# K and Q of the first self-attention with the tokens held stationary, and quarters of key/value units behind three turns

## The edit

K and Q are computed by `project`: the 64 tokens are stationary and 256 columns of weights stream past, where the weights were stationary and 64 tokens streamed. Each result (tokens x features, in two halves of the partitions) is copied out of PSUM and turned by two transposes on TensorE, K ahead of the projection of V and Q behind it. In `FILL`, quarters move from "soft1" and "ln3" to "ln1", "heads" and "rest", and one quarter each stands behind `turn_xn(2)` and `turn_xn(3)` under the new names "ln2b" and "ln3b". The lists that tie splits to units are as they were.

```diff
-FILL = [..., ("mix", 8), ("ln1", 0), ("heads", 0), ("soft1", 9), ("pv1", 3),
-        ("ln2", 10), ("route", 0), ("ffn1", 2), ("ffn2", 0), ("ffn3", 3), ("ffn4", 2), ("ln3", 8), ("q0", 5), ("rest", 50), ("last", 4)]
+FILL = [..., ("mix", 8), ("ln1", 1), ("heads", 3), ("soft1", 6), ("pv1", 3),
+        ("ln2", 9), ("ln2b", 1), ("route", 0), ("ffn1", 2), ("ffn2", 0), ("ffn3", 3), ("ffn4", 2), ("ln3", 5), ("ln3b", 1), ("q0", 5), ("rest", 51), ("last", 4)]
...
+        hk, hq = r1[:, 512:768], r1[:, 768:1024]
# TensorE
             turn_xn(1)
             fill("ln1")
             pe.wait_ge(s["xT_ready"], 1)
-            for i, n in ((I_WK, 3), (I_WQ, 4)):
+            for i, n in ((I_WK, 7), (I_WQ, 3)):
                 item(i)
-                w = slot(i).rearrange("p (k n) -> p k n", k=KC)
-                for c in range(KC):
-                    for kc in range(KC):
-                        mm = pe.matmul(ps[:, n, T * c:T * c + T], w[:, kc, P * c:P * c + P], xT[:, kc, :],
-                                       start=(kc == 0), stop=(kc == KC - 1))
-                mm.then_inc(s["item_used"], 1)
+                project(n, xT, slot(i).rearrange("p (k n) -> p k n", k=KC)).then_inc(s["item_used"], 1)
+
+            def turn_heads(src, ready, n, done):
+                pe.wait_ge(s[ready], 1)
+                for j in range(2):
+                    mm = pe.transpose(ps[:, n, P * j:P * j + P], src[:, P * j:P * j + P], ident)
+                mm.then_inc(s[done], 1)
+
+            turn_heads(hk, "hk_ready", 4, "hkT_psum")
             item(I_WV)
...
+            turn_heads(hq, "hq_ready", 5, "hqT_psum")
             fill("heads")
...
             fill("ln2")
             turn_xn(2)
+            fill("ln2b")
...
             fill("ln3")
             turn_xn(3)
+            fill("ln3b")
# VectorE
             dve.wait_ge(s["item_used"], I_WK + 1)
+            dve.tensor_copy(hk, ps[:, 7, 0:256]).then_inc(s["hk_ready"], 1)
+            dve.wait_ge(s["hkT_psum"], 1)
             for b in range(B):
-                kTp = ps[:, 3, 0:256].rearrange("p (c b k) -> p c b k", c=KC, b=B)[:, :, b, :]
+                kTp = ps[:, 4, 0:256].rearrange("p (j h b k) -> p h j b k", j=2, h=2, b=B)[:, :, :, b, :]
                 for c in range(KC):
-                    ins = dve.tensor_tensor(kbd[:, b, c, :, :], kTp[:, c, :].unsqueeze(1)...
+                    ins = dve.tensor_tensor(kbd[:, b, c, :, :], kTp[:, c // 2, c % 2, :].unsqueeze(1)...
...
             evac("ln2")
+            evac("ln2b")
...
             evac("ln3")
+            evac("ln3b")
# ScalarE
             act.wait_ge(s["item_used"], I_WQ + 1)
-            act.activation(qTs, ps[:, 4, 0:256].rearrange("p (c t) -> p c t", c=KC), ACT.Copy).then_inc(s["qT_sb"], 1)
+            act.activation(hq, ps[:, 3, 0:256], ACT.Copy).then_inc(s["hq_ready"], 1)
+            act.wait_ge(s["hqT_psum"], 1)
+            act.activation(qTs.rearrange("p (h j) t -> p h j t", h=2),
+                           ps[:, 5, 0:256].rearrange("p (j h t) -> p h j t", j=2, h=2), ACT.Copy).then_inc(s["qT_sb"], 1)
...
             evac("ln2")
             copy_xT(2)
+            evac("ln2b")
...
             evac("ln3")
             copy_xT(3)
+            evac("ln3b")
# GpSimd: evac("ln2b") behind evac("ln2"), evac("ln3b") behind evac("ln3")
```

More of the change, by code:

```diff
@@ L54 @@
 ITEMS = 34
-FILL = [("start", 4), ("start2", 4), ("start3", 4), ("quant", 4), ("quant2", 8), ("mix", 8), ("ln1", 0), ("heads", 0), ("soft1", 9), ("pv1", 3),
-        ("ln2", 10), ("route", 0), ("ffn1", 2), ("ffn2", 0), ("ffn3", 3), ("ffn4", 2), ("ln3", 8), ("q0", 5), ("rest", 50), ("last", 4)]
+FILL = [("start", 4), ("start2", 4), ("start3", 4), ("quant", 4), ("quant2", 8), ("mix", 8), ("ln1", 1), ("heads", 3), ("soft1", 6), ("pv1", 3),
+        ("ln2", 9), ("ln2b", 1), ("route", 0), ("ffn1", 2), ("ffn2", 0), ("ffn3", 3), ("ffn4", 2), ("ln3", 5), ("ln3b", 1), ("q0", 5), ("rest", 51), ("last", 4)]
 WARM = [("first", 14), ("norm4", 11), ("turn4", 3), ("soft2", 6), ("move", 1), ("norm5", 11), ("turn5", 3), ("rank", 2)]
@@ L81 @@
 xq_ready xqT_psum xqT_ready ctx_aff q2_ready mix_done x_new
-kbd_ready qT_sb vbd_zero vbd_ready s_done s_shift e_done pt_ready o_done ot_ready
+hk_ready hq_ready hkT_psum hqT_psum kbd_ready qT_sb vbd_zero vbd_ready s_done s_shift e_done pt_ready o_done ot_ready
 router_done lg_ready re_done gate_ready gateT_psum gateT_ready
@@ L778, in _ @@
             dve.wait_ge(s["item_used"], I_WK + 1)
+            dve.tensor_copy(hk, ps[:, 7, 0:256]).then_inc(s["hk_ready"], 1)
+            dve.wait_ge(s["hkT_psum"], 1)
             for b in range(B):
-                kTp = ps[:, 3, 0:256].rearrange("p (c b k) -> p c b k", c=KC, b=B)[:, :, b, :]
+                kTp = ps[:, 4, 0:256].rearrange("p (j h b k) -> p h j b k", j=2, h=2, b=B)[:, :, :, b, :]
                 for c in range(KC):
-                    ins = dve.tensor_tensor(kbd[:, b, c, :, :], kTp[:, c, :].unsqueeze(1).to_broadcast([P, HPC, S]),
+                    ins = dve.tensor_tensor(kbd[:, b, c, :, :], kTp[:, c // 2, c % 2, :].unsqueeze(1).to_broadcast([P, HPC, S]),
                                             hmask.unsqueeze(2).to_broadcast([P, HPC, S]), ALU.mult)
@@ L1209, in _ @@
             rsqrt_var(2)
-            for name in ("ln2", "route", "ffn1", "ffn2", "ffn3", "ffn4"):
+            for name in ("ln2", "ln2b", "route", "ffn1", "ffn2", "ffn3", "ffn4"):
                 evac(name)
```

## The computation

```python
x = x + xattn_quantised(layernorm(x), ctx)
x = x + self_attn(layernorm(x), w_q, w_k, w_v, w_o)       # 32 heads of 16
x = x + moe_ffn(layernorm(x), ...)                        # 16 experts, top 2, and a shared one
x = x + cross_attn(layernorm(x), ctx, Wq, Wk, Wv, Wo)     # 32 query heads, 8 key/value heads of 128
x = x + head_attn(layernorm(x), ...)
x = x + lora_ffn(layernorm(x), ...)

def self_attn(x, w_q, w_k, w_v, w_o):
    q, k, v = (heads(x @ w.T) for w in (w_q, w_k, w_v))
    attn = softmax(q @ k.T / 4)
    return (attn @ v) @ w_o.T
# of cross_attn, independent of the tokens:
k = rmsnorm((ctx @ Wk.T) per head); v = ctx @ Wv.T
```

## Baseline

| | |
|---|---|
| time, median of 2 runs | 262.61 us (261.52 to 263.71) |
| the profiled execution: its own time, its span | 262.34 us, 260.5 us |
| busy TensorE (PE), VectorE (DVE), ScalarE (ACT) | 244.8 us (94%), 113.3 us (43%), 108.8 us (42%) |
| granted TensorE clock, mean | 0.983 of full speed |
| quarters of units, L331 | 384 matmuls, 95.4 us busy |
| nine quarters behind the first scores, by the chain of waits | 43.00 us to 49.34 us |
| turns of a unit's keys, L340 | 64 of 128x128, 9.6 us busy |

### One profiled run, no edit

One profiled execution on the slowest core, in us unless ns is written; L12 is line 12 of the kernel. 1 busy time (PEld: TensorE's weight loads), 2 busy tenths in 40 slices (PEclk: granted clock), 3 DMA queues, 4 the chain that ended last, 5 costly groups with the idle time before them and its releaser, 6 DMA issues.

```text
span 260.5 us, 4537 instructions
## 1 busy us (share of the span) xinstructions
PE 244.8 (94%) x1802; PEld 165.4 (64%) x1806; DVE 113.3 (43%) x322; ACT 108.8 (42%) x292; POOL 29.4 (11%) x47
## 2 busy tenths in 40 slices
PE   8899999999998999599999999999999999998693
PEld 3677798877353657233788888757666667475451
DVE  2788843662852305424322210045444451346454
ACT  4688103847242135523697732255334340033110
POOL 1000000243010012113134410000000000100010
PEclk9999999999999999899999999999999999999898
DMA  6999939549689999089930001049974000000000
GB/s 204 340 414 421 411 96 351 245 146 402 181 346 425 423 420 423 42 331 396 429 137 0 0 4 40 3 169 420 437 286 172 30 3 0 3 1 3 5 0 20
DMA packets 9093, 53.25 MB, mean 204 GB/s; under 512 B 1200, under 2 KB 1456, under 8 KB 3184
## 3 DMA queue, kind: packets, MB, share of 16 engines
q1 hardware_dynamic: 9072, 52.97, 52.3%
HBM read 52.83 MB, written 0.13 MB: 203 GB/s over the span
## 4 chain that ended last, share of the span: by engine, by line
PE 81%; DMA 6%; DVE 5%; ACT 4%; issue 1%; SPq 1%; DVEq 0%; POOL 0%; ACTq 0%; POOLq 0%
PE ps L331 30%; PE ps L542 6%; PE ps L594 6%; PE ps L563 6%; PE ps L575 5%; PE ps L362 4%; PE ps L455 3%; DMA ring<-in_items 3%; PE ps L401 3%; PE ps L505 3%; PE ps L585 3%; DMA kT<-in_kv 3%; PE ps L340 3%; PE ps L346 1%; PE ps L615 1%
## 5 line engine op out<-in xcount | busy, mean ns | idle before, releaser
L331 PE MATMUL ps<-wsp,cts 128*128 128x512 f32 x384 | 95.4, 399 | 0.8 <-DVE wsp L703 0.8
L331 PEld LDWEIGHTS ps<-wsp,cts 128*128 128x128 f32 x384 | 70.1, 188 | 18.0 <-issue 2.5
L914 DVE CUSTOM_DVE_ANT_0 r<-ps,kn 128x512 f32<-128x512 f32 x16 | 11.1, 692 | 32.1 <-PE ps L575 32.1
L693 DVE TENSOR_SCALAR kn<-kn,sc 128x128 f32<-128x128 f32 x64 | 13.9, 280 | 22.2 <-POOL sc L1197 22.2
L1153 ACT ACTIVATE r<-r,sc 128x512 f32<-128x512 f32 x16 | 11.6, 726 | 24.2 <-DVE sc L914 24.2
L1036 ACT ACTIVATE ksq<-kn 128x128 f32<-128x128 f32 x64 | 19.1, 299 | 0.5
L542 PE MATMUL ps<-ring,xT 128*64 128x512 f32 x64 | 16.1, 655 | 3.0 <-ACT xT L1057 3.0
L1201 POOL TENSOR_TENSOR sc<-sc 64x1 f32<-64x1 f32 x6 | 3.6, 608 | 132.3 <-DVE sc L722 99.4
L1041 ACT ACTIVATE V<-ps 128x512 f32<-128x512 f32 x16 | 9.6, 598 | 20.0 <-PE ps L331 19.9
L594 PE MATMUL ps<-r,V 128*128 128x128 f32 x128 | 17.0, 277 | 0.1
L1197 POOL TENSOR_TENSOR sc<-sc 128x4 f32<-128x4 f32 x16 | 16.7, 1042 | 1.3
(11 more groups left out here) (197 smaller groups left out, 302.3 us busy)
## 6 DMA issues: line engine op xcount, KB each, us to landing
ring<-in_items SPq DMA_DIRECT2D x34, 1024.0 KB, 8.4
lastw<-in_l1w SPq DMA_DIRECT2D x5, 1024.0 KB, 9.1
kT<-in_kv SPq DMA_DIRECT2D x12, 256.0 KB, 5.9
V<-in_ctx SPq DMA_DIRECT2D x2, 1024.0 KB, 9.6
kT<-in_kv SPq DMA_DIRECT2D x2, 1024.0 KB, 9.9
lastw<-in_late SPq DMA_DIRECT2D x1, 1416.0 KB, 15.6
r<-in_fb SPq DMA_DIRECT2D x1, 1408.0 KB, 5.7
V<-in_kv SPq DMA_DIRECT2D x1, 1024.0 KB, 9.7
```

The costliest lines, as they stand in the source:

```text
L331: mm = pe.matmul(bank(u % 2), a, w, start=(kc == 0 and q == 0), stop=(kc == KC - 1 and q == 2))
L693: ins = dve.tensor_scalar(cols, cols, rk[v % 2][:, g:g + 1], None, ALU.mult)
L914: dve.tensor_tensor_reduce(pb[u % 3], bank(SBANKS[u % 3]), nmask, 1.0, 3.0e38, ALU.add, ALU.min, pmx[:, u:u + 1]).then_inc(s["pmax_ready"], 1)
```

## A guess before measuring

The prediction took TensorE to bound the kernel. Its terms, -3.8 + 0.6 + 0.3 + 5.5 - 4.6 + 1.5 - 0.6 + 1.6, summed to +0.5 us, no measurable change: 263.0 us, range 259.0 to 266.0.

## Timing with the edit

Run time went up by 2.0%.

The changed kernel took 267.48 us (median of 11 runs, 266.12 to 270.37) against 262.51 us (median of 10); the ratio is 1.0197, 95% interval 1.0151 to 1.0243. It is slower by 5.0 us, clear of the noise, though the interval leaves open whether by more or less than 2%; the time is outside the predicted range of 259.0 to 266.0 us.

What follows compares the result with a forecast made beforehand.

Steps and rivals of the forecast that it cites:

- K and Q as two projections: K and Q, 7.36 us before, replaced by two projections in the form taking 3.60 us elsewhere: 3.76 us removed.
- four turns of K and Q: Four added turns on TensorE, at 0.15 us each by the table: 0.6 us given back.
- quarter behind the turn of the second layer's tokens: The quarter behind the first turn must wait for VectorE's split ending at 33.12 us: about 0.3 us more waiting.
- TensorE's wait for the softmax: Splits ahead of the softmax delay it to about 52.7 us; TensorE, with six quarters behind the scores, idles some 5.5 us.
- third normalisation (fourth layer), wait and clock: Unit 16 ends behind the copy of the tokens, so the 3.00 us wait and 1.6 us clock loss go: 4.6 us saved.
- turn of the first Q step, behind VectorE's split: At the third normalisation VectorE's split stands ahead of the first Q norm; its turn waits about 1.5 us.
- quarter behind the turn of the third layer's tokens: The quarter behind the second turn saves about 0.6 us.
- lower clock behind the long wait: After the 5.5 us idle the clock falls as it did behind the 3.00 us wait: another 1.6 us.
- The strongest way to the other side: Splits hold the softmax up only about 1 us, both gains stand: about 256.5 us; faster by over 2% had chance 0.08.

## Afterwards

### Why the prediction was wrong

The main cause of the slowdown is one of order. Four more quarters stand ahead of the scores (one ahead of K, three behind Q), and with them a unit of keys ends ahead of the softmax and no longer behind it. ScalarE's and VectorE's splits of the next weights are tied to that unit's end, so they went ahead of the softmax in the same queues. TensorE then waited 8.46 us for the probabilities, where it had not waited, and worked on at half clock. With the two splits tied to the next unit, and nothing else touched, the wait was 0.30 us and the kernel took 257.31 us: 2.2% faster than the kernel before (0.978, interval 0.9718 to 0.9843), and not 2.0% slower.

The prediction named this mechanism, and the parts that offset it, and put the net at +0.5 us. It failed in the size of two terms of its sum. It started ScalarE's split at 44.0 us and so put ScalarE's wait for the split's weights at nothing, where 3.10 us were measured; and it took the clock's loss over from a much shorter wait. Every term, forecast and as the traces show it:

| term | forecast, us | measured, us |
|---|---|---|
| K and Q as two projections | -3.8 | -3.7 (7.36 to 3.63) |
| four turns of K and Q | +0.6 | +0.6 (0.37 and 0.19 to the next start) |
| quarter behind the turn of the second layer's tokens | +0.3 | +0.4 (wait 0.58 to 0.96) |
| **TensorE's wait for the softmax** | **+5.5** | **+8.5** (none to 8.46) |
| third normalisation (fourth layer), wait and clock | -4.6 | -4.7 (3.00 to none, 8.78 to 7.09) |
| turn of the first Q step, behind VectorE's split | +1.5 | +1.7 (none to 1.73) |
| quarter behind the turn of the third layer's tokens | -0.6 | -0.6 (wait 0.57 to none) |
| **lower clock behind the long wait** | **+1.6** | **+3.0** (5.71 to 8.71) |
| sum | +0.5 | +5.2 (medians: +5.0) |

In the two traces the stretch that holds all these terms, from the turn of the second layer's tokens (at 31.86 us before, 32.88 after) to the last group of quarters (12 matmuls, at 168.21 and 174.59), grew by 5.36 us. That the sum comes so near is in part luck: smaller differences are not in it, among them two waits for loaded weights in the third layer, 0.7 us together before and none after.

- The wait was mis-sized because I took the weights for landed when ScalarE comes to split them. ScalarE came at 45.5 us and found them at 48.6. The load had been issued at 39.2 us and took 9.3 us, among other loads of 1 MB, at 413 GB/s in the stretch from 44.5 to 48.9 us. The page before had a time for loads of this kind, in its last column:

```profile
kT<-in_kv SPq DMA_DIRECT2D x2, 1024.0 KB, 9.9
```

Counted from the issue at 39.2 us that gives 49.1, near the 48.6 measured. With that load issued two items earlier the wait was 5.24 us, the forecast's 5.5, and the kernel took 264.48 us. The Trainium skill, "DMA: Bandwidth & Descriptors", section "Specifications", gives 435 GB/s as the ceiling of the fabric; the 413 GB/s of this trace is near it. That fits loads that share one limit, but no run here issued this load alone.

- The clock was mis-sized because I copied its loss from a wait of 3.00 us, 1.6 us, to a longer one. Behind the 8.46 us wait three groups took 8.71 us (2.42 + 4.21 + 2.08) where they had taken 5.71 (1.43 + 2.33 + 1.95). Behind the 5.24 us wait of the earlier load the first two took the same 2.42 and 4.21 us. With matmuls whose result nothing uses in the wait, the groups had their old times (1.43, 2.37 and 1.95 us), the product with V started as late as without them, and the kernel took 265.28 us: the lower clock comes from the idle time, and not from the work itself.
- The strongest way to the other side, splits that hold the softmax up for only about 1 us and a time of 256.5 us, did not happen in this kernel. (With the prediction's other terms, -6.6 us, that way gives 257.0 us and not 256.5.) The 257.31 us of the kernel with the splits moved came by another way: there the splits do not stand ahead of the softmax at all.
- The form of K and Q was sized rightly. Alone, with all quarters in their old places, it gave 260.05 us (0.9874, interval 0.9803 to 0.9944).

The moved quarters seem a gain too, as far as two kernels can say it: the change with the splits moved took 257.31 us, the form alone 260.05, four executions each, and the intervals of their ratios overlap a little. In their traces the stretch from the turn of the second layer's tokens to the last group of quarters took 131.1 and 134.0 us (136.4 in the kernel before). The moved quarters without the new form were not run.

### What to carry to other kernels

Where work is tied to a counter (the end of a unit, a tile), moving the counter moves all that is tied to it in every engine's queue: read, for each engine, what now stands ahead of the critical step, and price it with its own waits. A wait that ends on a load is sized by that load's time to land from the page, counted from its issue, and not by the engine's own time. A long idle stretch of TensorE costs twice, the wait and the half clock behind it (8.5 and 3.0 us here), and the second part is read from a wait of like length or left as a range.

### What the runs showed of the hardware

The low clock outlasted the idle time by more than I had expected. With the idle time from 48.9 to 57.3 us the granted clock was at 0.50 before the work began again, and stayed there until about 64 us, so more than 6.5 us of work ran at half speed. Behind the wait of 3.00 us in the kernel before (104.6 to 107.6 us) it was otherwise. The columns are a stretch and its length, busy time and count of TensorE's matmuls, of its weight loads, of VectorE, ScalarE and GpSimd, then the granted clock, the DMA share and GB/s:

```profile
104.50:107.50 3.00, 0.09 (x2) 0.00 (x0) 0.31 (x2) 3.00 (x9) 1.26 (x2) 1.00 0.13 55
107.50:109.50 2.00, 1.92 (x8) 0.60 (x10) 2.00 (x1) 0.03 (x1) 0.00 (x0) 0.71 0.00 0
109.50:111.90 2.40, 2.40 (x8) 0.70 (x6) 0.09 (x1) 0.00 (x0) 0.00 (x0) 0.53 0.38 55
111.90:114.00 2.10, 2.10 (x12) 0.71 (x10) 0.39 (x1) 0.60 (x1) 0.00 (x0) 1.00 0.75 304
```

The clock was full through the whole wait and fell only when TensorE was at work again: in finer steps it is 1.00 up to 108.2 us and 0.50 from 108.4 to 111.7 us, so about 3.4 us of work ran at half speed, about half of what it was behind the long wait. Behind the 5.24 us wait of the kernel with the earlier load, in its one trace, it was as behind the long one: 0.50 when the work began, at 54.15 us, and until about 61 us. How much of this is the length of the wait and how much the kind of work behind it was not tried.
